# Value products moved from the end of the odd steps to their start, in the first phase of a four-layer kernel

**Trace summary.** The page is one execution under the profiler, slowest core; times in us unless marked ns, Lnnn a source line. Parts: engine busy times, 40 slices in busy tenths (PEclk is TensorE's granted clock), DMA queues, the critical chain, the costliest instruction groups (busy, mean ns, idle before and its releaser), DMA issues.

```text
span 2629.8 us, 48799 instructions
## 1 busy us (share of the span) xinstructions
PE 2467.9 (94%) x14260; PEld 1159.7 (44%) x14260; DVE 1824.5 (69%) x2067; ACT 1677.2 (64%) x3216; POOL 642.2 (24%) x741
## 2 busy tenths in 40 slices
PE   4999999999999999999999998899999999999997
PEld 2333333333333333333333333366555565565653
DVE  3887887888888888888888886345565555555562
ACT  1677777777777777777777776545544555445551
POOL 3322312312313313313213210022222222222220
PEclk8899999999999999999999998899999999999998
DMA  2132232232232232232232231104333343334324
GB/s 52 30 70 56 49 73 55 51 73 54 51 74 53 49 77 54 48 78 54 47 77 55 47 66 27 30 25 112 80 88 104 104 103 80 96 96 112 96 73 112
DMA packets 170802, 179.62 MB, mean 68 GB/s; under 512 B 36616, under 2 KB 137992, under 8 KB 170760
## 3 DMA queue, kind: packets, MB, share of 16 engines
q1 hardware_dynamic: 170184, 177.91, 29.5%
q10 hardware_dynamic: 576, 1.18, 0.3%
HBM read 67.81 MB, written 50.89 MB: 45 GB/s over the span
## 4 chain that ended last, share of the span: by engine, by line
PE 83%; ACT 8%; issue 3%; DVE 2%; SPq 1%; DMA 1%; POOL 1%; ACTq 0%; DVEq 0%; POOLq 0%
PE banks L1384 23%; PE banks L1396 19%; PE banks L1535 9%; PE banks L1522 6%; ACT probs L913 6%; PE banks L1546 4%; PE banks L1311 3%; PE banks L1490 2%; PE banks L1477 2%; PE banks L1274 2%; PE banks L1373 2%; PE banks L1321 1%; PE banks L1485 1%; PE banks L1456 1%; PE banks L1314 1%
## 5 line engine op out<-in xcount | busy, mean ns | idle before, releaser
L1113 DVE TENSOR_REDUCE neg_max<-banks 128x1 f32<-128x1024 f32 x1024 | 1233.4, 1221 | 286.4 <-PE banks L1373 285.0
L913 ACT ACTIVATE probs<-banks 128x512 f32<-128x512 f32 x2048 | 1094.4, 601 | 355.5 <-PE banks L1384 352.3
L1384 PE MATMUL banks<-qs,ks 50*128 50x512 f32 x2048 | 800.4, 457 | 73.9 <-ACT probs L913 65.0
L1373 PE MATMUL banks<-ks,qs 48*128 48x512 f32 x2048 | 798.8, 464 | 12.8 <-DMA ks<-parts 9.1
L1384 PEld LDWEIGHTS banks<-qs,ks 50*128 50x128 f32 x2048 | 330.6, 185 | 709.2 <-ACT probs L913 407.1
L1396 PE MATMUL banks<-probs,v_ones 128*32 128x512 f32 x4096 | 550.5, 610 | 0.0
L1373 PEld LDWEIGHTS banks<-ks,qs 48*128 48x128 f32 x2048 | 333.2, 188 | 40.3 <-DVE neg_max L1113 26.6
L1535 PE MATMUL banks<-probs,v_new 128*128 128x512 f32 x512 | 261.9, 609 | 0.0
L1522 PE MATMUL banks<-ks,qs 128*128 128x512 f32 x768 | 247.1, 433 | 1.3 <-ACT rest L984 1.2
L1200 DVE TENSOR_REDUCE neg_max<-banks 128x1 f32<-128x1024 f32 x128 | 156.6, 1224 | 128.6 <-PE banks L1522 128.3
L655 POOL TENSOR_SCALAR v_ones<-v_new 128x256 f32<-128x256 f32 x64 | 25.3, 405 | 592.7 <-PE banks L1396 537.9
(11 more groups left out here) (183 smaller groups left out, 2657.3 us busy)
## 6 DMA issues: line engine op xcount, KB each, us to landing
qs<-parts SPq DMA_DIRECT2D x384, 64.0 KB, 2.3
ks<-parts SPq DMA_DIRECT2D x366, 64.0 KB, 2.3
up_dram<-centered SPq DMA_DIRECT2D x64, 256.0 KB, 3.2
z_h<-up_dram SPq DMA_DIRECT2D x64, 256.0 KB, 4.3
down_dram<-parts SPq DMA_DIRECT2D x128, 128.0 KB, 2.2
v_ones<-down_dram SPq DMA_DIRECT2D x32, 512.0 KB, 4.8
x_in<-in_x SPq DMA_DIRECT2D x16, 512.0 KB, 3.3
heads_out<-pv SPq DMA_DIRECT2D x256, 32.0 KB
```

Source lines behind the costliest of these rows:

```text
L913: nc.scalar.activation(probs[:, g % RING, q, :], banks[:, ring_bank(i, j), :], ACT.Exp, scale=SCALE0).then_inc(s_exp, 1)
L1113: nc.vector.tensor_reduce(neg_max[:, p % 2, j, c:c + 1], banks[:, 2 * j:2 * j + 2, :].rearrange("n a m -> n (a m)"), AX_X, ALU.max, negate ...
L1373: ins = nc.tensor.matmul(banks[:, 2 * (t % 2) + k, :], qs[r:r + KROWS, p, c * P:(c + 1) * P], ks[r:r + KROWS, p, k * HALF:(k + 1) * HALF], ...
L1384: nc.tensor.matmul(bank, ks[r:r + KROWS + 2, p, c * P:(c + 1) * P], qs[r:r + KROWS + 2, p, k * HALF:(k + 1) * HALF], start=True, stop=True ...
```

**Starting point.**

| | before |
|---|---|
| median of three runs | 2633.17 us |
| profiled execution, its own time | 2631.55 us |
| its span | 2629.8 us |
| granted TensorE clock, mean | 0.979 |
| PE busy, whole span | 94% |
| DVE, ACT, POOL busy | 69%, 64%, 24% |
| 800 to 900 us (first phase): PE, DVE, ACT busy | 95.79, 81.60, 76.75 us |
| share of the chain of waits: PE, ACT | 83%, 8% |

**Reference program.**

```python
qkv = x_norm @ qkv_w.T                    # (B, N, 3*C), N = 1024, C = 128
q, k, v = ...                             # 8 heads of 16
attn = softmax(einsum('bhnd,bhmd->bhnm', q, k) * scale, axis=-1)
out = einsum('bhnm,bhmd->bhnd', attn, v)
out = out @ proj_w.T + proj_b + x_flat
```

**Modification.** The two calls of `values` move, unchanged, from behind the logits and scores of an odd step to ahead of them. They then stand directly behind the even step's job, or behind its logits where it has none. The ring of banks and the order of the other engines stay as they are.

```diff
                 for u in range(STEPS):
                     t = u + LAG
+                    if u % 2 and u < PV_LAG and last:
+                        values(CHUNKS + (u - PV_LAG) // 2, i - 1)
+                    if u % 2 and u >= PV_LAG and this:
+                        values((u - PV_LAG) // 2, i)
                     for k in range(2):
 
                         if this:
...
                             score(t - STEPS, k, i + 1)
-                    if u % 2 and u < PV_LAG and last:
-                        values(CHUNKS + (u - PV_LAG) // 2, i - 1)
-                    if u % 2 and u >= PV_LAG and this:
-                        values((u - PV_LAG) // 2, i)
                     for name in jobs_at(i, u):
                         job(i, name)
```

**Estimate beforehand.** The first phase was taken as bound by TensorE and, in turn, the three-bank ring between logits and exps. 9 x 0.39 + 13 x 0.07 = 4.4, say 4.8 us per image, about 75 us in all, gave 2708 us, range 2675 to 2735.

**After the run.** Slower: a run takes 1.8% more time than it did.

The median is 2680.64 us (2678.23 to 2683.08, three runs) against 2633.17 us before: a ratio of 1.0179, 95% interval 1.0154 to 1.0203, or about 47 us more. The profiled execution took 2683.08 us with a span of 2679.8 us, 50.0 us longer than before.

A forecast was written before the change was run, and what follows sets the result against it.

The forecast's parts named there:

- The four logits form one burst and the job waits for the odd step's exps: First phase, pair of steps: the odd step's exps lose their cover, so the job starts 1.70 us after the values end.
- 0.08 us for passing the release on: First phase, from the last exp to the next job: estimated time to pass on the release, within the 1.70 us.
- A long pair takes 0.39 us more: First phase, pairs with a long job, 9 per image: 3.75 us instead of about 3.36, about 0.39 more each.
- A short pair takes 0.07 us more: First phase, pairs with a short job, 13 per image: from 3.17 to 3.24 us, about 0.07 more each.
- some more where a pair has two jobs: First phase, pairs with two jobs: an extra that raises the image's loss from 4.4 to, say, 4.8 us.
- Pairs without a job only rotate their cycle: First phase, pairs of steps without a job: they keep their cycle, only rotated, so no time is added.
- 4.8 us per image, 75 us over 16 images: Whole kernel: the pairs' added time, about 75 us with some jobs lacking in first and last image, all setting the end.
- The other side: First phase: joined logits save 0.19 us in about 20 pairs of 16 images, 61 us less, 2572 us; chance of faster 0.06.

**Why the prediction was right in direction and too high.**

Main cause: before the change, the long value products stood behind the odd step's logits, whose exps ScalarE takes, and ahead of the next job (an independent product for another image; the long ones, q, k, v, projection and Gram matrix, take 1.06 us and more). The odd step's exps, of which this job waits for the last since it shares a ring of three PSUM banks with the logits, ran under the values. With the values directly behind the job, logits come in bursts of four, nothing long is left for these exps to run under, and a long job starts only when they are done. A pair of steps with a q job takes 3.72 us instead of 3.37, and the whole kernel 2680.64 us instead of 2633.17. With the values moved only behind the eight long jobs of an image, the kernel took 2670.06 us against 2634.41, 36 us of the change's 47; moved everywhere else but in the last image, it took 2636.43 us, no measurable difference. With the long jobs' products halved, the two orders differed by 23 us instead of 47.

The Trainium skill bears on this twice. Its page "Perfetto Trace Analysis", under "Optimizing Tensor Performance", "Matmuls", says that independent groups should rotate through PSUM banks so that the emptying of one overlaps the products of the next. The trace agrees: where exps emptied banks under a long product, a q pair took 3.37 us. Rotation alone was not enough here: with the same three banks the pair went to 3.72 us because the order left nothing to overlap with. The Trainium skill's page "PSUM — Partial Sum Buffer", "Specifications (TRN2)", gives 8 banks per partition; the kernel holds four for scores, three in the ring and one for values, so a fourth ring bank could not be tried without another layout.

Point by point:

- *The four logits form one burst and the job waits for the odd step's exps.* Shown by the chain after: logits 0.44, exp 0.61, logits 0.50, job. The job starts 1.61 us after the values; I had estimated 1.70. The first exp starts 0.46 us after the values and not 0.54, and the two exps take 1.09 us for the 1.08 that I counted. My 0.08 us for passing the release on came from no row; in the timeline after the change the job follows the end of the second exp by 0.05 us.
- *A long pair takes 0.39 us more, 9 of them per image 3.5 us.* Measured 0.35 to 0.42 more for eight of them, 2.94 us in all; the ninth, a q job with a shift (a short transpose) in its step, lost nothing (3.90 to 3.83). Before the change its odd step had waited for the job's result to be moved out, 0.61 us on ScalarE; now the value products stand in that wait.
- *A short pair takes 0.07 us more, 13 of them about 0.9 us, and some more where a pair has two jobs.* This is the step that failed. I took the length of one kind, `tout` (three transposes) at 0.55 us, for all. Before the change a pair with a short job had a floor near 3.18 us, set by the even step's exps, under which a shift of 0.33 us was free; after it, the pair is about 2.61 us plus the job. The two meet at about 0.57 us, so a pair with a shorter job got faster. The three pairs with a shift alone gave back 1.09 us per image and the nine others with a short job lost 0.22 together: 0.87 us less time, where I had counted 0.9 more. For two jobs in one pair I had added 0.4 us; the only such pair is the ninth long one, which lost nothing.
- *Pairs without a job only rotate their cycle.* True within 0.06 us, except in one pair (step 50), where the values now wait for ScalarE to move out their bank: 0.55 us per image, which I had not seen.
- *4.8 us per image, 75 us over 16 images.* Measured 2.51 us in the middle images, 38 us over the first fifteen, and 11.7 us in the last, where I had expected less than elsewhere. There a chain of small products runs through VectorE, and its move now queues behind a row maximum of 1.23 us. With the values ahead in that image alone the kernel took 2642.23 us against 2634.05. Of the 8.6 us by which that image grew, 4.2 lie in the ten pairs with these small products in both steps, and 1.0 in two pairs without a job, where the values wait for their bank.
- *The other side: joined logits save a weight load, 61 us.* The saving is there: within a burst the third logits start 0.24 us after the second, without an exposed load (829.96 and 830.20 us in the trace after the change). But it was conditional on the exps not ending the wait, and in the long pairs they do.

That the time fell into my range of 2675 to 2735 us is in part luck. The loss in the last image, whose cause I did not have, is about 8 us; with that taken off, about 2672 us would be left.

What stays open: of the 11.7 us of the last image, 3.3 lie in the Gram pair (7.58 us for 4.29), which ran almost wholly in a stretch of half clock in that execution (granted clock 0.51 from 1711.5 to 1718.5 us). With the values ahead in that image alone the Gram pair took 4.65 us and the image 8.6 us more, so the order itself accounts for about 8 to 9.

**What to carry to other kernels.**

In a loop that shares a ring of buffers, write down for each wait what the waiting engine does meanwhile: two long independent products belong into two different waits, not one behind the other. A product shorter than the wait it stands in is free there, and its length counts only where it stands behind the wait; so compute each kind of job with its own length. A list of waits names what ended each idle time, not what costs time; moving one kind of pair at a time tells that.

**What the runs showed of the hardware.**

Two things were not expected. A q product over 256 columns took 0.70 us where the one over 512 took 1.12 us, in the same place behind the exps. Twice 0.70 less 1.12 leaves 0.28 us that did not shrink with the columns. The two weight loads fit this, with 0.30 us together at either size, but no run here separates them from the rest. The timeline with the products halved, values ahead:

```profile
813.03 0.30 PEld L1312 LDWEIGHTS banks<-xn,w 128*128 128x128 f32 x2 [0.30 <-ACT probs L913]
813.03 0.70 PE L1312 MATMUL banks<-xn,w 128*128 128x256 f32 x2
```

And TensorE's clock fell to its lower level, 1.2 GHz, in the midst of the busy first phase. This is one execution of the kernel with the values ahead only behind the long jobs, in three stretches (us of the stretch, then PE, PEld, DVE, ACT and POOL busy, granted clock, DMA share and GB/s):

```profile
1240.00:1265.00 25.00, 23.39 (x136) 9.45 (x138) 17.86 (x19) 17.47 (x34) 6.62 (x6) 1.00 0.34 58
1265.00:1272.00 7.00, 7.00 (x29) 2.21 (x25) 4.05 (x6) 2.90 (x7) 1.12 (x1) 0.51 0.56 160
1272.00:1300.00 28.00, 26.16 (x177) 11.07 (x173) 22.79 (x23) 20.57 (x41) 0.41 (x1) 1.00 0.26 58
```

TensorE had been busy for 23.39 of 25 us before the fall. The image it hit took 104.68 us where its neighbours took 102.2, so 2.5 us were lost once; no run here shows what set it off.
